# Layer-norm modulation of two chunks moved from GpSimd to VectorE, and statistics moved between tiles

## The diff under test

Chunks 2 and 3: VectorE no longer writes normalised rows for GpSimd to modulate; it forms (x - mean) * scale and then times rstd plus shift, as was done for chunk 1 (L787, L794). GpSimd's two passes are gone. The statistics of chunk 2 are taken at j = 2 of block 0 rather than at j = 7; those of chunk 3 stay at j = 7 of block 2. The statistics of the rows that a mixer block leaves are taken at j = 2 of the next block, not at the end of j = 1.

```diff
-            def ln1_normalise(c):
+            def ln1_modulate(c):
                 dve.wait_ge(resid_ok, c)
                 if c >= 3:
                     for f in range(KD):
                         dve.wait_ge(kn_ok[f], c)
-                normalise(h_tok, tok[:, c], mean_var, rstd, rstd_ok, c + 1, norm_ok)
+                dve.wait_ge(mod_copied, 2)
+                dve.wait_ge(stats_ok, c + 1)
+                for t in range(TT):
+                    later(nc.vector.scalar_tensor_tensor(out=h_tok[:, t, :], in0=tok[:, c, t, :], scalar=mean_var[:, t, 0:1],
+                                                         in1=mod_scale[:, :], op0=ALU.subtract, op1=ALU.mult))
+                dve.wait_ge(rstd_ok, c + 1)
+                settle()
+                for t in range(TT):
+                    last = nc.vector.scalar_tensor_tensor(out=h_tok[:, t, :], in0=h_tok[:, t, :], scalar=rstd[:, t:t + 1],
+                                                          in1=mod_shift[:, :], op0=ALU.mult, op1=ALU.add)
+                last.then_inc(h_ok, 1)
...
-                if layer == FFN:
-                    return
+
+            def ln2_stats(b):
                 for g in range(2):
                     dve.wait_ge(rows_ok[g], b + 1)
-                token_stats(tok[:, c], stats2, mean_var2, stats2_ok)
+                token_stats(tok[:, BLOCKS[b][1]], stats2, mean_var2, stats2_ok)
...
-                if j == J - 1 and b + 1 in PROJECT_IN:
+                if j == (2 if b == 0 else J - 1) and b + 1 in PROJECT_IN:
                     ln1_stats(PROJECT_IN[b + 1])
...
-                        ln1_normalise(c)
+                        ln1_modulate(c)
...
                 if j == 1:
                     take_rows(b - 1)
+                if j == 2 and BLOCKS[b - 1][0] == MIX:
+                    ln2_stats(b - 1)
...
-            def modulate(c):
-                pool.wait_ge(norm_ok, c - 1)
-                wide = mod_scale[:, :].unsqueeze(1).to_broadcast([P, TT, D])
-                link(nc.gpsimd.tensor_tensor(h_tok[:, :, :], h_tok[:, :, :], wide, ALU.mult))
-                wide = mod_shift[:, :].unsqueeze(1).to_broadcast([P, TT, D])
-                nc.gpsimd.tensor_tensor(h_tok[:, :, :], h_tok[:, :, :], wide, ALU.add).then_inc(h_ok, 1)
...
                     token_rstd(c)
-                    modulate(c)
                     token_rms(c)
```

More of the change, by code:

```diff
@@ L207, in adaln_kernel @@
         w_lo_ok = [[sem(f"w_lo_ok{layer}_{j}") for j in range(J)] for layer in (MIX, FFN)]
-        stats_ok, rstd_ok, norm_ok = sem("stats_ok"), sem("rstd_ok"), sem("norm_ok")
+        stats_ok, rstd_ok = sem("stats_ok"), sem("rstd_ok")
         h_ok, h_sum_ok, h_rms_ok, hs_ok = sem("h_ok"), sem("h_sum_ok"), sem("h_rms_ok"), sem("hs_ok")
```

## The computation

```python
h = layernorm(x) * (1 + ca) + sa
x = x + ga * attn(h)       # h + swiglu_out(sigmoid(q) * cumsum(exp(k) * v) / cumsum(exp(k))), q, k, v from rms(h)
h = layernorm(x) * (1 + cb) + sb
x = x + gb * ffn(h)        # (silu(h @ w_gate.T) * (h @ w_up.T)) @ w_down.T
```

## The kernel as it stood

| what | value |
|---|---|
| median of 3 runs | 354.62 us |
| profiled execution, time | 353.82 us |
| profiled execution, span | 352.0 us |
| TensorE matmul busy | 332.4 us (94%) |
| VectorE busy | 238.7 us (68%) |
| ScalarE busy | 184.5 us (52%) |
| GpSimd busy | 84.4 us (24%) |
| TensorE waiting for hid_lo (L971), whole span | 5.8 us in 6 waits |

### One profiled run, no edit

How to read it: one execution, slowest core, us unless ns; L and a number is a source line. 1 busy time by engine, 2 the same in 40 slices (tenths; PEclk the granted TensorE clock), 3 DMA queues, 4 the chain that set the end, 5 groups by cost and what they waited for, 6 DMA issues and landing times.

```text
span 352.0 us, 4899 instructions
## 1 busy us (share of the span) xinstructions
PE 332.4 (94%) x1794; PEld 279.5 (79%) x1794; DVE 238.7 (68%) x409; ACT 184.5 (52%) x341; POOL 84.4 (24%) x79
## 2 busy tenths in 40 slices
PE   5896998999799999999899999999999999999994
PEld 3563576887688888888788888887888888888884
DVE  4699699899978828999753427997643365255334
ACT  4589988643555775583633455584432223343220
POOL 1122068601799720051680000041000000000000
PEclk9999999999999999999999999999999999999999
DMA  8994000000000000000010000000010000001001
GB/s 262 396 427 141 0 0 0 2 0 2 1 0 3 0 2 0 0 3 1 0 61 0 3 0 0 2 1 2 0 60 2 0 0 2 1 2 61 2 0 60
DMA packets 7304, 13.16 MB, mean 37 GB/s; under 512 B 1136, under 2 KB 5744, under 8 KB 6768
## 3 DMA queue, kind: packets, MB, share of 16 engines
q1 hardware_dynamic: 6864, 12.59, 9.7%
q10 hardware_dynamic: 416, 0.26, 0.2%
HBM read 10.75 MB, written 2.10 MB: 36 GB/s over the span
## 4 chain that ended last, share of the span: by engine, by line
PE 60%; DVE 27%; issue 6%; ACT 2%; DMA 2%; SPq 1%; DVEq 0%; POOL 0%
PE out_ps L433 6%; PE out_ps L435 6%; PE out_ps L434 6%; PE up_ps L408 6%; PE up_ps L409 6%; PE up_ps L413 6%; PE gate_ps L409 5%; PE gate_ps L408 5%; PE gate_ps L413 5%; DVE up_ps L964 3%; DMA wmod<-wmod 2%; DVE k_fm L869 2%; DVE hid_lo L971 2%; DVE tok L942 2%; DVE out_fm L938 2%
## 5 line engine op out<-in xcount | busy, mean ns | idle before, releaser
L964 DVE TENSOR_TENSOR up_ps<-up_ps,sil 128x512 f32<-128x512 f32 x64 | 44.4, 694 | 49.0 <-PE up_ps L413 48.2
L628 ACT ACTIVATE hid_hi<-up_ps 128x512 fp32r<-128x512 f32 x64 | 38.3, 599 | 71.2 <-DVE up_ps L964 71.1
L971 DVE TENSOR_TENSOR hid_lo<-up_ps,hid_hi 128x512 fp32r<-128x512 f32 x64 | 43.9, 685 | 35.2 <-ACT hid_hi L628 27.9
L622 ACT ACTIVATE sil<-gate_ps 128x512 f32<-128x512 f32 x64 | 38.3, 599 | 45.3 <-PE gate_ps L413 45.1
L433 PE MATMUL out_ps<-mix_down_hi,hid_hi 128*128 128x256 f32 x128 | 36.1, 282 | 1.0 <-DVE out_fm L938 1.0
L435 PE MATMUL out_ps<-mix_down_hi,hid_lo 128*128 128x256 f32 x128 | 36.2, 283 | 0.0
L435 PE MATMUL out_ps<-ffn_down_hi,hid_lo 128*128 128x256 f32 x128 | 36.2, 283 | 0.0
L434 PE MATMUL out_ps<-ffn_down_lo,hid_hi 128*128 128x256 f32 x128 | 36.2, 283 | 0.0
L434 PE MATMUL out_ps<-mix_down_lo,hid_hi 128*128 128x256 f32 x128 | 36.2, 283 | 0.0
L433 PE MATMUL out_ps<-ffn_down_hi,hid_hi 128*128 128x256 f32 x128 | 36.1, 282 | 0.0
L408 PE MATMUL up_ps<-y_hi,mix_up_hi 128*128 128x512 f32 x64 | 25.5, 399 | 4.7 <-DVE hid_lo L971 4.5
(11 more groups left out here) (215 smaller groups left out, 775.0 us busy)
## 6 DMA issues: line engine op xcount, KB each, us to landing
ffn_up_raw<-wffn_up SPq DMA_DIRECT2D x2, 1024.0 KB, 16.8
out<-tok SPq DMA_DIRECT2D x8, 256.0 KB, 2.3
tok<-x SPq DMA_DIRECT2D x3, 512.0 KB, 20.8
mix_up_raw<-wmix_up SPq DMA_DIRECT2D x1, 1536.0 KB, 12.3
wmod<-wmod SPq DMA_DIRECT2D x1, 1024.0 KB, 8.5
ffn_down_raw<-wffn_down SPq DMA_DIRECT2D x1, 1024.0 KB, 19.9
wqkv_raw<-wqkv SPq DMA_DIRECT2D x3, 256.0 KB, 8.5
mix_down_raw<-wmix_out SPq DMA_DIRECT2D x1, 768.0 KB, 13.8
```

Of the source, the lines that this page charges most:

```text
L622: nc.scalar.activation(sil[:, t % 2, :], gate_ps[t % 2][:, :], ACT.Silu).then_inc(silu_ok, 1)
L628: nc.scalar.activation(hid_hi[:, t % HS_SLOTS, :], up_ps[t % 2][:, :], ACT.Copy).then_inc(hid_hi_ok, 1)
L964: nc.vector.tensor_tensor(up_ps[t % 2][:, :], up_ps[t % 2][:, :], sil[:, t % 2, :], ALU.mult).then_inc(hid_ok, 1)
L971: nc.vector.tensor_tensor(hid_lo[:, s, :], up_ps[t % 2][:, :], hid_hi[:, s, :].bitcast(f32), ALU.subtract).then_inc(hid_lo_ok, 1)
```

## Expected

The prediction took TensorE as the bound, busy for 332 of 352 us. Waits of 0.81 + 2.18 + 1.0 = 4.0 us, less 0.5 us, gave 3.5 us off 354.6: 351.1 us, range 350.1 to 353.2.

## Timing with the edit

The edit saved 1.4% of the run time.

The kernel takes 349.18 us (median of 4 runs, 348.32 to 349.49) against 354.28 us before (four runs, one more than the table ahead has), a ratio of 0.9855 with a 95% interval of 0.9826 to 0.9884: 5.1 us faster. Executions of one kernel differ with the clock that TensorE was granted (17 more runs of the kernel before, made beside the experiments, have a median of 354.34 us, and took 352.99 to 353.38 us at a mean granted clock of 1.000 and 356.02 to 356.39 us at 0.990), so the parts of the change are sized from traces, counted from the first hidden tile on. The profiled execution took 348.88 us, with a span of 347.1 us against 352.0. TensorE's matmuls keep about their busy time and fill the shorter span better; GpSimd loses 10.3 us of work.

What follows compares the result with a forecast made beforehand.

Steps and rivals of the forecast that it cites:

- three TensorE waits: In block 1, 0.81 and 2.18 us for hid_lo, and in block 3, 1.0 us for out_fm: 4.0 us to remove.
- the stretched row sum: Block 1: VectorE's sum of taken rows took 3.50 us for two pieces while GpSimd modulated over the same SBUF; should shrink.
- the 2.18 us wait: Block 1 at 97.12: TensorE waits for hid_lo behind VectorE's sum of taken rows and then more statistics.
- GpSimd's passes stretch VectorE's instructions: Blocks 1 and 3: about 5 us of GpSimd work leaves each, so both stretched VectorE groups should shrink.
- VectorE's extra 2.1 us for each chunk: Blocks 1 and 3: eight VectorE passes, about 3.5 us, replace four of about 1.4; most of the addition should be hidden.
- the sum: Whole kernel: 4.0 us of waits removed, less 0.5 us for block 0, is 3.5 us off 354.6.
- The 0.5 us set aside for statistics in block 0: Block 0, where VectorE is nearly full: an estimated 0.5 us lost to statistics pushed into it.
- The way to a slower kernel: Blocks 1 and 3: VectorE is short, 2.1 us added before hid_lo and out_fm in both; 356.6 us; slower had chance 0.06.

## Looking back

### Why the prediction was right in direction and too small

The prediction said 351.1 us, 3.5 us off; the kernel took 349.18 us, 5.1 us off.

The main cause of the 5.1 us is VectorE's order of work: statistics no longer stand in front of a hid_lo that TensorE is about to need. With the statistics moved alone and the modulation left on GpSimd the kernel took 350.4 us, and its trace, counted from the first hidden tile, gained 3.53 of the 4.58 us that the whole change gained. The second cause is GpSimd's modulation over SBUF while VectorE wanted it in block 3, worth the other 1.05 us on top. Taken the other way round, the modulation moved alone gained 1.97 us (351.7 us), and the statistics were worth 2.61 us on top of it: order is the larger cause either way.

That the kernel would get faster because three TensorE waits (0.81 and 2.18 us for hid_lo in block 1, 1.0 us for out_fm, the gated output rows, in block 3) go away: right. All three are gone, and the other waits for VectorE that the profile lists are unchanged.

That both the statistics and the stretched row sum made the 2.18 us wait: right, though removing the statistics was enough. With the statistics moved and GpSimd still modulating, the row sum took 2.56 us rather than 1.28 and no wait was left in block 1; with GpSimd's passes gone and the row statistics put back, 0.56 us was left.

That GpSimd's passes stretch VectorE's instructions: right, and shown. With two passes that nothing needs added on GpSimd in the finished kernel, the row sum went from 1.28 to 3.54 us, the x_lo pair (the low part of the feed-forward input) from 1.29 to 4.29, and 4.55 us were lost in the trace.

That VectorE's extra 2.1 us for each chunk would mostly be hidden: right. The size was 1.66 + 1.67 - 1.39 = 1.94 us, and in the whole change about 0.24 us of it comes out, in the third tile of block 1. That loss is in each of the three traces with both the modulation and chunk 2's statistics moved, and is absent with the statistics moved alone. It is the statistics' move that makes room for the passes: with the modulation moved alone, a wait of 0.23 us for out_fm came up in block 1, beside 0.83 and 0.55 us for hid_lo.

The step that failed is the sum, "0.81 + 2.18 + 1.0 = 4.0 us of waits to remove, less 0.5 us": 3.5 us, where the trace gained 4.58 from the first tile on. Two of its terms were too small. First, it took a wait to be worth the idle time listed. By the starts of the gate groups (the first matmuls of each hidden tile) before and after, the three waits were worth 1.12, 2.48 and 1.20 us, 4.8 in all. Second, it put blocks 2 and 4 at nothing; there too the row statistics stood in front of a hid_lo, and moving them gained 0.17 and 0.16 us with no wait listed at that place. The 0.5 us set aside for statistics in block 0 came out right by luck: block 0 lost 0.15 us, and 0.36 us was lost in the first and third tiles of block 1, which the sum did not foresee.

Why a wait costs more than is listed can be read from TensorE's timeline. Before, at the 0.81 us wait:

```profile
84.84 0.61 PE L413 MATMUL gate_ps<-y_lo,mix_up_hi 128*128 128x512 f32 x2
86.26 0.50 PE L408 MATMUL up_ps<-y_hi,mix_up_hi 128*128 128x512 f32 x1 [0.81 <-DVE hid_lo L971]
86.60 0.40 PE L409 MATMUL up_ps<-y_hi,mix_up_lo 128*128 128x512 f32 x1
```

After, at the same place:

```profile
84.74 0.62 PE L413 MATMUL gate_ps<-y_lo,mix_up_hi 128*128 128x512 f32 x2
85.20 0.39 PE L408 MATMUL up_ps<-y_hi,mix_up_hi 128*128 128x512 f32 x1
85.42 0.39 PE L409 MATMUL up_ps<-y_hi,mix_up_lo 128*128 128x512 f32 x1
```

Without a wait the matmul records overlap: the next begins 85.20 - 84.74 = 0.46 us after the pair's start, though the pair is recorded for 0.62. The listed idle time counts from the recorded end, so it leaves out about 0.16 us, and a wait shorter than that is not listed at all. The first matmul behind the wait then lasts 0.50 us instead of 0.39. Together that is 0.27 us of the 0.31 by which this wait was worth more than listed.

Of the 4.9 us between the spans of the two profiles, 0.36 us arose ahead of the first hidden tile, where nothing was changed; it belongs to the executions and not to the change.

The way to a slower kernel, that VectorE itself is what is short and its extra passes push hid_lo and out_fm back: it is real, as the modulation moved alone shows, but even there the kernel gained 0.8 us in block 1 and 1.2 in block 3.

### What to carry to other kernels

Where one engine serves another in program order, look at what stands directly in front of each handover: moving two groups of 1.8 us of statistics, one to an earlier tile and one behind the handover, was worth more here than taking some 5 us of work off GpSimd in each of two blocks. Count a removed wait of TensorE at its listed idle time plus some 0.2 to 0.3 us, as in these traces, and look at every block that holds the moved work, also those in which no wait is listed. An idle GpSimd does not make work on it free: its passes over SBUF have to be laid where VectorE, on the path, is not reading two tiles of SBUF.

### What the runs showed of the hardware

VectorE and GpSimd did not share SBUF by halves; an instruction of VectorE with two inputs in SBUF waited for GpSimd's whole pass. In the kernel after with two passes added on GpSimd, the two x_lo instructions lasted (minimum, median and maximum in ns):

```profile
L970 DVE TENSOR_TENSOR x_lo<-x_fm,x_hi x2: 1496/2186/2875, 169.4 to 170.8; 128x512 fp32r<-128x512 f32 x2
```

The first began at 169.39, when GpSimd's first pass still had until 167.93 + 2.41 = 170.34, and ended at 169.39 + 1.50 = 170.89, some 0.55 us behind it; the second ended at 169.39 + 4.29 = 173.68, 0.54 us behind the second pass (170.42 + 2.72 = 173.14). By themselves they take 0.69 us each. The Trainium skill, page "SBUF — State Buffer", section "Who interferes with whom", describes the pair of ports that the two engines have in common as an exclusive lock, held for a whole instruction; these rows agree.

Which VectorE instructions are hit also shows. In the same kernel the out_fm pair, which reads PSUM and one SBUF tile, took 1.28 us at 89.62 in the middle of a GpSimd pass (88.59 to 91.00), the same as without one, and hid_lo and the products, which also have one input in PSUM, kept 0.68 and 0.69 us. The same section says that a VectorE instruction with at most one SBUF input, outside its two-port modes, does not contend with GpSimd, and that one with two SBUF inputs contends with a GpSimd instruction that reads SBUF; the trace agrees, with 0.69 us going to 2.88.

One input in SBUF is not a safe rule by itself. VectorE's timeline of the kernel after, the four normalising passes of x_tok, from one SBUF tile with scalars, in block 1 and in block 2:

```profile
99.07 5.83 DVE L811 TENSOR_SCALAR x_tok<-tok,mean_var,rstd 128x256 f32<-128x256 f32 x4
...
160.22 1.35 DVE L811 TENSOR_SCALAR x_tok<-tok,mean_var,rstd 128x256 f32<-128x256 f32 x4
```

In block 1 GpSimd was at work on the residual and then on weights. TensorE waited for neither. The section names this operation among those that may run in a two-port mode and then take the lock; which mode ran is not in the profile. In block 2 the passes started about 0.32 us apart for 256 elements, and the x_lo instructions 0.60 us apart for 512, so no doubled rate shows, and what held the passes up in block 1 stays open.
